# Routing half B of a top-2 mixture of experts segment by segment, and running its thirty-nine tiles as one pipeline

### What does this kernel compute?

```python
t = t + L3_attn(_ln_t(t))
t = t + L3_ffn(_ln_t(t))

def _L3_ffn_ref(x, Wg, bg, W1, b1, W2, b2):          # E = 8 experts, K = 2, DFF = 256
    logits = jnp.einsum('bsd,de->bse', x, Wg) + bg
    topk_vals, topk_idx = jax.lax.top_k(logits, K)
    topk_w = jax.nn.softmax(topk_vals, axis=-1)
    ...
    h = jnp.einsum('bsd,edf->bsef', x, W1) + b1
    a, g = jnp.split(h, 2, axis=-1)
    act = jax.nn.silu(a) * g
    expert_out = jnp.einsum('bsef,efd->bsed', act, W2) + b2
    return jnp.einsum('bse,bsed->bsd', weights_per_expert, expert_out)
```

### What does the change do?

Half B's two segments become two routing groups (`GROUPS`), each with its own pick, rank, slots and eight scatters; half A stays one. Segment 2 is normalised on VectorE alone, and its transposition stands ahead of segment 3's projection on TensorE. The late tiles' table is computed behind the bias of tile 4, the fifth counted from zero. Early and late tiles are one pipeline without a drain, the late tiles' first two batches are gathered behind the tile before them, and `DOWN_LAG` is 4. The two results of a token stand side by side in `y_hbm`, and SyncE loads them in four transfers of one segment each. The numbers of warm-up matmuls (`keep_busy`) are changed.

```diff
+GROUPS = ((0, NTH), (NTH, NTH + TPS), (NTH + TPS, NT))
-STARTS = tuple(range(0, FULL, TPS)) + (FULL,) + tuple(range(FULL + 2, TILES, TPS))
+STARTS = tuple(range(0, FULL, TPS)) + (FULL, FULL + 2) + tuple(range(FULL + 4, TILES, TPS))
-INDEXED = (0, FULL, FULL + 6, FULL + 18, TILES)
-TURN_LAG, DOWN_LAG = 3, 5
+LATE_BATCH = STARTS.index(FULL)
+INDEXED = (0, FULL, FULL + 8, FULL + 20, TILES)
+TURN_LAG, DOWN_LAG = 3, 4
...
+def gathered_behind(m):
+
+    return [q for q in (LATE_BATCH, LATE_BATCH + 1) if m == FULL - 1 + q - LATE_BATCH]
...
-            for k in range(2):
-                there = y_hbm[k * T:(k + 1) * T].rearrange("(p t) c -> p t c", t=NT)
-                eng.dma_start(y_in[s][:, k], there[:, TPS * s:TPS * s + TPS]).then_inc(y_in_sem[s][k], 16)
+            there = y_hbm.rearrange("(p t k) c -> p t k c", t=NT, k=2)
+            eng.dma_start(y_in[s], there[:, TPS * s:TPS * s + TPS]).then_inc(y_in_sem[s], 16)
...
-            load_y(sp, 0)
-            load_y(sp, 2)
+            for s in range(NS):
+                load_y(sp, s)
...
-            rows_ready(0)
-            for k in range(2):
-                for t in range(NTH):
-                    send_row(0, k, t)
-            rows_ready(1)
-            for k in range(2):
-                for t in range(NTH):
-                    send_row(1, k, t)
+            for g in range(3):
+                send_group(g)
             for m in range(TILES):
                 send_y(m)
...
             turn_out3(3)
+            turn_normed(3, 2)
             project3(3)
-            for s in (2, 3):
-                turn_normed(3, s, busy=4)
-                logits(1, s, busy=2)
-
-            rank(1)
+            logits(1, 2)
+            turn_normed(3, 3, busy=6)
+            logits(1, 3)
+            rank(1, busy=2)
+            rank(2, busy=10)
...
-                keep_busy(p, 4 if q == 0 else 0)
+                keep_busy(p, {0: 8, LATE_BATCH: 4}.get(q, 0))
...
-                keep_busy(p, {0: 10, 1: 2, 2: 2}.get(m, 0))
+                keep_busy(p, {0: 4, 1: 2, 2: 2, 4: 12, FULL: 3}.get(m, 0))
...
-            for stretch, (first, end) in enumerate(PARTS):
-                for m in range(first, end + DOWN_LAG):
-                    if up_at(stretch, m):
-                        for q in gathered_at(m):
-                            gather(q)
-                        up(m)
-                    if turned_at(stretch, m):
-                        turn_act(m - TURN_LAG)
-                    if down_at(stretch, m):
-                        down(m - DOWN_LAG)
+            for m in range(TILES + DOWN_LAG):
+                for q in gathered_at(m):
+                    gather(q)
+                if m < TILES:
+                    up(m)
+                if TURN_LAG <= m < TILES + TURN_LAG:
+                    turn_act(m - TURN_LAG)
+                if m >= DOWN_LAG:
+                    down(m - DOWN_LAG)
+                for q in gathered_behind(m):
+                    gather(q)
...
             add_projected(3)
             stats(3, 3)
+            shifted_logits(1, 2, bg[:])
+            wait(dve, emptied(("lg", 1, 2)))
+            find_top(1)
             finish(3, 3)
-            for s in (2, 3):
-                shifted_logits(1, s, bg[:])
+            pick_first(1)
+            pick_second(1)
+            weigh(1)
+            shifted_logits(1, 3, bg[:])
+            place_slots(1)
+            wait(dve, emptied(("lg", 1, 3)))
+            find_top(2)
+            dve.tensor_tensor(region[2], region[1], chosen_of[1], ALU.add)
+            pick_first(2)
+            pick_second(2)
+            weigh(2)
+            place_slots(2)
...
-            pick_first(1)
-            pick_second(1)
-            weigh(1)
-            place_slots(1)
-            place_other_tiles()
             gathered_low(0)
...
+            for m in range(TILES + 1):
+                if m < TILES:
+                    biased_hidden(m)
+                if m:
+                    gated_act(m - 1)
...
+                if m == 1:
+                    index_rows(0)
+                if m == 4:
+                    place_other_tiles()
```

More of the change, by code:

```diff
@@ L73, in gathered_at @@
 def gathered_at(m):
[L75 to L92, removed]
+    return [q for q, tiles in enumerate(BATCHED) if not LATE_BATCH <= q <= LATE_BATCH + 1 and
+            max(tiles[0] - (2 if q == LATE_BATCH + 2 else 3), 0) == m]
+def gathered_behind(m):
+    return [q for q in (LATE_BATCH, LATE_BATCH + 1) if m == FULL - 1 + q - LATE_BATCH]
 def psum_groups():
@@ L168, in psum_groups @@
             keys += [("O3", b - 1)]
-    keys += [("OT3", 2), ("O3", B - 2), ("y3", 2), ("O3", B - 1), ("OT3", 3), ("y3", 3),
-             ("LT", 3, 2), ("lg", 1, 2), ("LT", 3, 3), ("lg", 1, 3), ("rank", 1)]
-    for stretch, (first, end) in enumerate(PARTS):
-        for m in range(first, end + DOWN_LAG):
-            if up_at(stretch, m):
-                keys += [("xg", q) for q in gathered_at(m)]
-                keys += [("h", m)]
-            if turned_at(stretch, m):
-                keys += [("at", m - TURN_LAG)]
-            if down_at(stretch, m):
-                keys += [("yy", m - DOWN_LAG)]
+    keys += [("OT3", 2), ("O3", B - 2), ("y3", 2), ("O3", B - 1), ("OT3", 3), ("LT", 3, 2), ("y3", 3),
+             ("lg", 1, 2), ("LT", 3, 3), ("lg", 1, 3), ("rank", 1), ("rank", 2)]
+    for m in range(TILES + DOWN_LAG):
+        keys += [("xg", q) for q in gathered_at(m)]
+        if m < TILES:
+            keys += [("h", m)]
+        if TURN_LAG <= m < TILES + TURN_LAG:
+            keys += [("at", m - TURN_LAG)]
+        if m >= DOWN_LAG:
+            keys += [("yy", m - DOWN_LAG)]
+        keys += [("xg", q) for q in gathered_behind(m)]
     keys += [("cT", 1)] + [("cb", 1, c) for c in range(NS)]
@@ L286, in build @@
         actT = at("actT", 19520, 3, 2, P)
-        y_in = [at(f"y_in{i}", (4160, 5184, 20288, 21312)[i], 2, TPS, P) for i in range(NS)]
+        y_in = [at(f"y_in{i}", (4160, 5184, 20288, 21312)[i], TPS, 2, P) for i in range(NS)]
         ys = at("ys", 22336, RING_Y, P)
@@ L301, in build @@
         token = at("token", 43504, NT)
-        picked = at("picked", 43520, 2, NTH, E8)
+        picked = at("picked", 43520, NT, E8)
         slots = at("slots", 43648, NTH, E8)
@@ L305, in build @@
         slot_f = at("slot_f", 43840, 2, NTH)
-        slot = at("slot", 43856, 2, 2, NTH, dtype=I32)
-        chosen_of = [at(f"chosen_of{i}", 43888 + 8 * i, E8) for i in range(2)]
+        slot = at("slot", 43856, 2, NT, dtype=I32)
+        chosen_of = [at(f"chosen_of{i}", (43888, 43896, 44200)[i], E8) for i in range(3)]
         share = at("share", 43904, E8)
@@ L312, in build @@
         taken = at("taken", 43936, E8)
-        region = [at(f"region{i}", 43944 + 8 * i, E8) for i in range(2)]
+        region = [at(f"region{i}", (43944, 43952, 44208)[i], E8) for i in range(3)]
         origin = at("origin", 43960, E8 + 1)
@@ L437, in build @@
         y_sent = [sem(f"y_sent{i}") for i in range(RING_Y)]
-        y_in_sem = [[sem(f"y_in{i}_{k}") for k in range(2)] for i in range(NS)]
+        y_in_sem = [sem(f"y_in{i}") for i in range(NS)]
         fin_act = sem("finished_by_act")
@@ L456, in normed @@
         def normed(stage, s):
+            if stage == 3 and s >= 2:
+                return normed_dve, 3 * NS // 2 + s
             return normed_dve if s % 2 else normed_act, stage * NS // 2 + s // 2 + 1
@@ L551, in row_of @@
                     return sp.value_load(tile_row[0:1, n:n + 1], min_val=0, max_val=SLOTS - P)
-                at_row = {n: row_of(n) for n in range(first, min(first + 10, end))}
+                at_row = {n: row_of(n) for n in range(first, min(first + 12, end))}
                 sp.wait_ge(rows_sent[stretch], 16 * 2 * NTH)
@@ L690, in _, with send_row, send_group @@
             pool.tensor_copy(xn_tm[:, :, P], token).then_inc(tokens_numbered, 1)
[L692 to L700, removed]
+            def send_row(k, t):
+                pool.indirect_dma_start(rows_hbm, bass.IndirectOffsetOnAxis(ap=slot[:, k, t:t + 1], axis=0),
+                                        xn_tm[:, t], None, bounds_check=SLOTS - 1,
+                                        oob_is_err=False).then_inc(rows_sent[t // NTH], 16)
+            def send_group(g):
+                first, end = GROUPS[g]
+                for s in range(first // TPS, end // TPS):
                     wait(pool, normed(3, s))
@@ L703, in rows_ready @@
                 pool.wait_ge(slotted, g + 1)
+                for k in range(2):
+                    for t in range(first, end):
+                        send_row(k, t)
             def send_y(m):
@@ L727, in _ @@
             xs = X_tm[:, TPS:2 * TPS]
-            pool.wait_ge(y_in_sem[1][0], 16)
-            pool.tensor_tensor(xs, xs, y_in[1][:, 0], ALU.add).then_inc(first_added, 1)
+            pool.wait_ge(y_in_sem[1], 16)
+            pool.tensor_tensor(xs, xs, y_in[1][:, :, 0], ALU.add).then_inc(first_added, 1)
```

(156 more changed lines are left out.)

12 lines of the change are left out of this document (6 added, 6 removed).

### What does the profiler show before the change?

One profiled execution on the slowest core, in us unless ns is written; L12 is line 12 of the kernel. 1 busy time (PEld: TensorE's weight loads), 2 busy tenths in 40 slices (PEclk: granted clock), 3 DMA queues, 4 the chain that ended last, 5 costly groups with the idle time before them and its releaser, 6 DMA issues.

```text
span 529.7 us, 9516 instructions
## 1 busy us (share of the span) xinstructions
PE 476.6 (90%) x3194; PEld 419.7 (79%) x3194; DVE 320.4 (60%) x821; ACT 215.2 (41%) x549; POOL 228.8 (43%) x193
## 2 busy tenths in 40 slices
PE   3999999999999999998998799899997878699953
PEld 2699999995899999985787567699797867488832
DVE  5965672575546762486655588735547576387733
ACT  1670000653450002465466266843622215266622
POOL 1605773900007770742326135704237167537652
PEclk9999999999999999998998699999999888799995
DMA  8997004000000002312000000000041211431116
GB/s 303 313 313 272 1 1 150 0 2 0 0 1 2 1 1 97 103 41 88 1 1 1 1 2 0 1 1 2 1 175 55 60 38 52 122 80 53 43 38 217
DMA packets 19182, 34.89 MB, mean 66 GB/s; under 512 B 5250, under 2 KB 14596, under 8 KB 18496
## 3 DMA queue, kind: packets, MB, share of 16 engines
q1 hardware_dynamic: 14528, 28.05, 16.6%
q0 software_dynamic: 2336, 4.46, 2.5%
q10 hardware_dynamic: 2272, 1.77, 1.0%
HBM read 28.97 MB, written 16.45 MB: 86 GB/s over the span
## 4 chain that ended last, share of the span: by engine, by line
PE 75%; DVE 7%; ACT 5%; issue 4%; POOL 4%; DMA 4%; SPq 0%; POOLq 0%; DVEq 0%; ACTq 0%
PE bank L805 20%; PE bank L904 4%; PE bank L768 4%; PE bank L906 3%; PE bank L905 3%; PE bank L774 3%; PE bank L868 3%; PE bank L1109 3%; PE bank L842 3%; PE bank L752 3%; PE bank L1124 2%; PE bank L1261 2%; PE bank L818 2%; PE bank L793 2%; POOL rows_hbm L694 2%
## 5 line engine op out<-in xcount | busy, mean ns | idle before, releaser
L581 POOL TENSOR_TENSOR ring<-band,pw 128x640 f32<-128x640 f32 x54 | 85.0, 1599 | 108.9 <-PE bank L805 91.4
L805 PE MATMUL bank<-ring,G 128*128 128x128 f32 x960 | 107.5, 275 | 0.0
L805 PEld LDWEIGHTS bank<-ring,G 128*128 128x128 f32 x960 | 107.4, 192 | 0.0
L581 DVE TENSOR_TENSOR ring<-band,pw 128x640 f32<-128x640 f32 x42 | 58.5, 1426 | 12.5 <-PE bank L805 12.5
L710 POOL DMA_INDIRECT y_hbm<-ys,y_row x39 | 39.0, 1000 | 26.1 <-ACT ys L1620 13.8
L694 POOL DMA_INDIRECT rows_hbm<-xn_tm,slot x32 | 32.1, 1002 | 41.2 <-DVE slot L2126 32.1
L1305 ACT ACTIVATE A<-bank 128x512 f32<-128x512 f32 x12 | 7.2, 598 | 92.0 <-PE bank L805 92.0
L2266 DVE TENSOR_TENSOR hb<-bank,b 128x512 f32<-128x512 f32 x39 | 26.9, 691 | 17.6 <-PE bank L906 15.0
L1604 ACT ACTIVATE sil<-hb 128x256 f32<-128x256 f32 x39 | 16.3, 418 | 35.0 <-DVE hb L2266 35.0
L1664 DVE COPY A<-bank 128x512 f32<-128x512 f32 x12 | 8.3, 691 | 34.8 <-PE bank L805 34.8
L904 PE MATMUL bank<-W1l,gh 128*128 x39 | 20.2, 518 | 7.0 <-DVE gl L2255 6.0
(11 more groups left out here) (302 smaller groups left out, 1118.5 us busy)
## 6 DMA issues: line engine op xcount, KB each, us to landing
rows_hbm<-in_pad SPq DMA_DIRECT2D x16, 651.8 KB, 16.6
rows<-rows_hbm SPq DMA_DIRECT2D x39, 66.0 KB, 2.0
W1r<-in_W SPq DMA_DIRECT2D x8, 256.0 KB, 3.0
b<-in_b SPq DMA_DIRECT2D x1, 2048.0 KB, 8.1
band<-in_band SPq DMA_DIRECT2D x4, 480.0 KB, 8.2
band<-in_band SPq DMA_DIRECT2D x1, 1920.0 KB, 7.7
W<-in_W SPq DMA_DIRECT2D x1, 1024.0 KB, 4.8
y_in<-y_hbm SPq DMA_DIRECT2D x4, 256.0 KB, 6.8
```

Of the source, the lines that this page charges most:

```text
L581: return eng.tensor_tensor(ring[:, (layer * NG + g) % RING].rearrange("p k (c w) -> p k c w", c=GC), band[:, g].unsqueeze(2).to_broadcast( ...
L805: ins = pe.matmul(p[:, i * P:(i + 1) * P], G[:, g, kh * B:kh * B + P], ring[:, (layer * NG + g) % RING, kh], start=(kh == 0), stop=(kh == ...
```

### How long did it take before?

| what | value |
|---|---|
| time, median of 3 runs | 530.64 us (527.7 to 531.25) |
| the profiled execution: time, span | 531.55 us, 529.7 us |
| mean granted TensorE clock | 0.952 of full speed |
| PE busy | 476.6 us (90%) |
| DVE (VectorE) busy | 320.4 us (60%) |
| ACT (ScalarE) busy | 215.2 us (41%) |
| POOL (GpSimd) busy | 228.8 us (43%) |
| scatters of token rows (line 694): 32 | 32.1 us busy, mean 1002 ns |
| scatters of results (line 710): 39 | 39.0 us busy, mean 1000 ns |

### What did the forecast say?

The prediction took GpSimd's scatters of half B's rows, which every late tile awaits, to set the end; 4.4 us from scatters, minus 2 for the drain, plus 2.4 at the tail, about 5 us, gave 525.3 us, range 520.5 to 530.5.

### Faster or slower?

Slower: a run takes 1.9% more time than it did.

| | before | after |
|---|---|---|
| time, median | 530.79 us (527.7 to 531.25, 4 runs) | 540.61 us (538.63 to 541.63, 4 runs) |
| ratio, 95% interval | | 1.019 [1.0148, 1.0231] |
| profiled execution: time, span | 531.55, 529.7 us | 540.6, 538.6 us |
| mean granted TensorE clock | 0.952 | 0.957 |

The account below looks back on a forecast made before the run.

Parts of the forecast that it names:

- Scatters earlier by about 4.4 us: Half B on GpSimd: segment 2 scatters alone from 421.5, sixteen scatters end near 442, taking about 4.4 us off the path.
- The table leaves the path: Late tiles' table on VectorE moves behind the fourth bias, off the first tiles' path; late rows are in near 448.5.
- Early tiles end near 448: Early tiles on TensorE begin near 429 and, with the table's hole, end near 448, just as late rows land.
- About 2 us given back by the merged pipeline: Without the drain, the last early tiles' down products share TensorE with late ones, costing about 2 us of the gain.
- The tail, 1.5 to 3 us back: At the end, result loads (8.09 us) come in four ordered pieces, so first sums start sooner: 1.5 to 3 us.
- The way to no gain that the prediction named: VectorE's table amid early tiles, segment 3's slots at 433, TensorE's clock falling: late tiles start as before, 531 us.

### Why was the prediction wrong?

The prediction was 525.3 us, faster; the kernel took 540.61 us, 1.9% slower. The main cause is the constant `DOWN_LAG`, 4 instead of 5: it lets a tile's down product follow one step sooner behind ScalarE's copy of its operand. With it alone put back the changed kernel took 532.97 us, and the kernel before with it alone changed took 539.96 us instead of 531.49. The second cause is the place of the late tiles' table: with the lag at 5 and the table ahead of the early tiles the kernel took 525.5 us. Of the 15.3 us between forecast and result, putting the lag back gave 7.6 and moving the table a further 7.5, by the medians. That 525.5 lies beside the forecast is luck: it is another kernel than the one forecast, and several terms of the sum missed.

- **The step that failed: the rate of the late tiles was carried over unchanged.** The sum had three terms (4.4 us from earlier scatters, 2 us given back by the drain, 2.4 us at the tail) and none for the lag, though it stood among the changes. Measured, a late tile takes 1.88 us instead of 1.56, and the thirty tiles 10.0 us more. The down product loads `actT`, which ScalarE copies behind a SiLU that waits for the newest bias; with a lag of 4 the copy ends just when the product should start. With the copy put ahead of the SiLU, and the lag left at 4, the kernel took 530.82 us. Where the time goes is read from the trace: behind a down product TensorE reads the next tile's expert number into a register (0.6 us), and where this read starts late the next up product does too. From 462 to 510 us TensorE waits 3.8 us ahead of up products in the changed kernel and 0.9 us with the copy first, while its waits for `actT` (1.4 and 1.6 us) and its long down products (seven of 0.71 us instead of 0.45) are the same in both. The Trainium skill, in "PSUM — Partial Sum Buffer", section "Engine vs sequencer instructions", states that ScalarE's queue is strictly first in, first out, while a weight load of TensorE may overlap matmuls in flight. This case agrees on both: a copy whose transposes ran at 480.98 started only at 482.90, as the SiLU ahead of it ended (483.00), and the weight load of a down product whose copy was there in time started at 485.34, under the transposes ahead of it (485.23 to 485.61).
- **Scatters earlier by about 4.4 us: nearly, with some luck.** The first scatter was put at 421.5, as if it ran as soon as the slots are finished; the slots came at 421.80, the first scatter at 422.99 (426.66 before). The prediction's own terms, 407.9 and 12.6 and 2.5 us, add up to 423.0 and not to 421.5. The last scatter was forecast for about 442 and came at 442.44 (446.40 before), 4.0 us earlier.
- **"The table leaves the path": wrong.** The forecast had late rows in at 448.5. The table moved from the early tiles' path to the late tiles' path: it ran from 438.98 to 445.4, twelve reads of row numbers by SyncE followed at 0.55 us each, and the first late gather came at 454.86, 2.0 us later than before. So the 4.0 us never reached TensorE. With `DOWN_LAG` 5 and the table put first, as in the kernel before, the first late gather came at 449.81 and the kernel took 525.5 us.
- **Early tiles end near 448: too early.** The hole of 6.2 us on TensorE ran to 448.03, and the last early up product ended at 452.2. The prediction does not say how much of the table it let overlap with early tiles; on VectorE nothing did, as the next bias stood behind the table and started at 446.37.
- **About 2 us given back by the merged pipeline:** no run measures this by itself. With `DOWN_LAG` 5 the time from the first late gather to the last copy of a result was 54.0 us, against 53.9 us before, so at that lag the merged pipeline cost nothing that can be seen. The two are not quite alike, though: in the 12.1 us from 452.90 the mean granted clock was 0.72 before and 0.86 with the lag at 5, so a faster clock may hide some cost.
- **The tail, 1.5 to 3 us back: too large.** From the last scatter of results to the end it took 17.0 us instead of 18.1, a gain of 1.1 us. The wait for the loads fell from 8.09 to 4.83 us, but the end still had to wait for GpSimd's two additions and the transposes behind them.
- **The way to no gain that the prediction named:** the table in the middle of the early tiles, segment 3's slots at 433, and a lower clock, for 531 us. The slots came in time, at 426.91. The table and the clock were as named (granted clock 0.71 from 440 to 450), and with `DOWN_LAG` 5, where they are the main thing left, the kernel took 532.97 us. It was the second cause, not the first.
- **The sum:** 4.4 - 2 + 2.4 is 4.8 us, and 525.3 lies 5.3 us below the 530.64 us of the kernel before; this changes nothing in the outcome.

### What carries over to other kernels?

A lag between stages of a software pipeline is a budget for the longest chain through other engines, here up product, bias, SiLU, copy. Before it is cut by a step, add up that chain, and look at what stands ahead of its last link in that engine's order; if the lag must be short, put the copy ahead of the operation that waits for newer data (here 540.61 to 530.82 us). Look also at what stands behind the wait in the waiting engine: here a register read of 0.6 us came late in most tiles, and the next tile with it. Reading the number a step earlier may help; no run tried it. When work moves off one path, ask whose input it is: a table taken from in front of the early tiles landed in front of the late ones, with the register reads that depend on it.

### What did the runs show that I had not expected?

- An operand that comes late costs more than the wait for it. The waits for `actT` that the profile names were 1.4 us from 462 to 510 us, but in the 30 us from 470 to 500 TensorE did 32 matmuls fewer than the 192 of the kernel before. The larger part sits in gaps that the profile calls issue, ahead of up products (3.8 us from 462 to 510 us), where TensorE's read of a tile's expert number came late; some sits in longer down products (0.71 against 0.45 us).
- SyncE took 0.55 us to read one row number into a register, 6.5 us for twelve, which is as much as the whole table took to compute (6.4 us, 438.98 to 445.4).
- Four loads of 512 KB on one queue, 4 KB in a row for each partition, landed in a median of 5.3 us; eight of 256 KB on two queues had taken 6.8 to 7.2 us. Which of the two differences did it was not tried.
